# A selective scan with a feed-forward part: work moved between VectorE, ScalarE and GpSimd, and all five lists in a new order

### What does this kernel compute?

```python
proj = hidden_states @ in_proj_w.T                 # x: (8, 1024, 256), H=256, I=512
hs, gate = (proj[..., :I], proj[..., I:])
u = silu(depthwise_conv4(hs) + conv_b)
x_dbl = u @ x_proj_w.T                             # R + 2N = 64 + 32 columns
dt, Bm, Cm = rmsnorm(x_dbl[..., :R]), rmsnorm(x_dbl[..., R:R + N]), rmsnorm(x_dbl[..., R + N:])
dt = softplus(dt @ dt_proj_w.T + dt_proj_b)
h = exp(dt[..., None] * A) * h + (dt * u)[..., None] * Bm[:, :, None, :]   # for each of 1024 steps
y = (einsum('lbin,bln->bli', h_seq, Cm) + u * D) * silu(gate)
x = layernorm(x + y @ out_proj_w.T)
hidden = x @ W1 + b1
q = hidden + 0.1 * (cos(theta) * w_real + sin(theta) * w_imag) * w_imag * sin(theta + 0.1 * hidden)
out = layernorm(x + relu(q) @ W2 + b2)
```

### What does the change do?

- The normalised `dt` is made by ScalarE (a Copy with a scale) in place of VectorE. The relu, the rounding of the turns and the last operations of both layer norms go from VectorE to GpSimd.
- W1 is scaled in the setup so that the hidden value is already in turns. One value, with bias `zb`, serves the sine and the residual, W2 undoes the factor, and GpSimd's eight `zt` operations of a tile are left out. VectorE's four bias additions of a tile become one.
- The three inverse roots (two layer norms, the rms norms) are one Ln and one Exp over five columns; the convolution's bias goes into ScalarE's Silu.
- The decays have 12 slots in place of 8; of the 16 scan steps 5 in place of 11 are done whole, the others in two halves.
- All five lists have a new order; the second feed-forward product is one iteration later.

```diff
-LEAD = 6
+DSTEPS = 12
...
-WHOLE = (0, 1, 2, 4, 6, 7, 8, 9, 10, 13, 14)
-CONVS = 3
+TURNS = 0.1 * INV_2PI
+
+WHOLE = (0, 4, 13, 14, 15)
+CONVS = 4
...
+                    if t == 3 and j.on(0):
+                        exponents(j, 0, 12)
...
+                    if t == 15 and j.on(0):
+                        c_products(j, 0, 2)
+                    if t == 15 and j.on(0):
+                        c_products(j, 0, 3)
+                    if t < TS - 1 and j.on(0):
+                        spread_x(j, 0, t + 1)
+                    if t == TS - 1 and j.on(1):
+                        spread_x(j, 1, 0)
...
+                    if t == 0 and j.on(-4):
+                        ffn_down(j, -4, (2,))
+                    if t == 0 and j.on(0):
+                        exponents(j, 0, 10)
...
+                    if t == 8 and j.on(1):
+                        exponents(j, 1, 0)
...
+            def rstds(j, k):
+                if j.static + k < -AHEAD:
+                    return
+
+                act.wait_ge(s_b1, clipped(j, k - 1))
+                act.wait_ge(s_b2, clipped(j, k - 4))
+                act.wait_ge(s_red, clipped(j, k + 3))
+                act.wait_ge(s_x1, clipped(j, k - 2))
+                act.wait_ge(s_ln2, clipped(j, k - 5))
+                act.wait_ge(s_l, clipped(j, k + 2))
+                act.wait_ge(s_dtn, clipped(j, k + 2))
+                act.wait_ge(s_rstd, rounds(j, k - 1))
+                S.activation(rstd[:, :], var[:, 1:10:2], ACT.Ln, bias=eps[:, :]).then_inc(s_lv, 1)
+                act.wait_ge(s_lv, rounds(j, k))
+                S.activation(rstd[:, :], rstd[:, :], ACT.Exp, scale=-0.5).then_inc(s_rstd, 1)
...
+                    if t == 13 and j.on(3):
+                        act.wait_ge(s_rstd, rounds(j, 0))
+                        act.wait_ge(s_fs, j.count(2))
+                        S.activation(dtn[:, :], xd[:, 0:R], ACT.Copy, scale=rstd[:, 4:5]).then_inc(s_dtn, 1)
...
+            setup(V.scalar_tensor_tensor(zb[:, :], prow("b1"), TURNS, turn0[:, :], MUL, ADD))
+            setup(V.tensor_scalar(wf1[:, :, :], wf1[:, :, :], TURNS, None, MUL))
+            setup(V.tensor_scalar(wf2[:, :, :], wf2[:, :, :], 1.0 / TURNS, None, MUL))
...
+                if t == 7 and j.on(-2):
+                    dve.wait_ge(s_hm, j.count(-3, 2, 1))
+                    dve.wait_ge(s_q, j.count(-4))
+                    V.tensor_tensor(hid[:, j.slot(-2, 2), 0:MF // 2, :], G1[:, :].rearrange("p (m c) -> p m c", c=P),
+                                    zb[:, 0:MF // 2].rearrange("p (m a) -> p m a", a=1).to_broadcast([P, MF // 2, P]),
+                                    ADD).then_inc(s_hidA, 1)
...
-                    V.tensor_scalar(ot[:, slot, :], r2[:, :], st2[:, 6:7], st2[:, 8:9], SUB, MUL).then_inc(s_ln2, 1)
...
-                    V.tensor_scalar(kf[:, 0:MF // 2, :], kf[:, 0:MF // 2, :], 0.0, None, MAX)
...
-                    V.tensor_scalar(kr[:, 0:MF // 2, :], zt[:, 0:MF // 2, :], ROUND, ROUND, ADD, SUB)
...
-                    V.tensor_scalar(x1[:, :], r1[:, :], st1[:, 6:7], st1[:, 8:9], SUB, MUL).then_inc(s_x1, 1)
...
-                    V.tensor_scalar(kf[:, MF // 2:, :], kf[:, MF // 2:, :], 0.0, None, MAX).then_inc(s_act, 1)
...
-                    V.tensor_scalar(kr[:, MF // 2:, :], zt[:, MF // 2:, :], ROUND, ROUND, ADD, SUB).then_inc(s_k, 1)
...
-                    V.tensor_scalar(dtn[:, :], xd[:, 0:R], rs[:, 2:3], None, MUL)
...
-                    last = G.tensor_scalar(zt[:, m, :], hid[:, j.slot(k, 2), m, :], 0.1 * INV_2PI, turn0[:, m:m + 1], MUL, ADD)
...
+                    G.tensor_scalar(flat(kr[:, :, :]), flat(hid[:, j.slot(-2, 2), :, :]), ROUND, ROUND, ADD, SUB).then_inc(s_k, 1)
...
+                    G.tensor_scalar(x1[:, :], r1[:, :], var[:, 0:1], rstd[:, 0:1], SUB, MUL).then_inc(s_x1, 1)
...
+                    G.tensor_tensor(flat(kr[:, :, :]), flat(hid[:, j.slot(-2, 2), :, :]), flat(kr[:, :, :]), SUB).then_inc(s_f, 1)
...
+                    G.tensor_scalar(ot[:, slot, :], r2[:, slot, :], var[:, 2:3], rstd[:, 1:2], SUB, MUL).then_inc(s_ln2, 1)
...
+                        last = G.tensor_scalar(kf[:, m, :], kf[:, m, :], amp[:, m:m + 1], turn0[:, m:m + 1], MUL, SUB)
...
+                    G.tensor_scalar(flat(kf[:, :, :]), flat(kf[:, :, :]), 0.0, 1.0, MAX, MUL).then_inc(s_act, 1)
```

More of the change, by code:

```diff
@@ L76, in strip, with rounds, clipped, step_slot @@
     return 4 * (t % 4) + t // 4
+def rounds(j, k):
+    return max(j.static + k + AHEAD + 1, 0)
+def clipped(j, k, per=1):
+    return per * min(max(j.static + k + 1, 0), TILES)
+def step_slot(j, k, t):
+    return (TS * (j.static + k) + t) % DSTEPS
 def min_tile(j, k, per):
@@ L290, in body @@
                                           parts[:, i, q, :]).then_inc(m_pw, 16)
+                if j.on(-4):
+                    sp_.wait_ge(s_ln2, j.count(-4))
+                    slot = j.slot(-4, 2)
+                    for g in range(4):
+                        sp_.dma_start(out_t[bass.ds(j.tile(-4), 1), :, g, :, :].rearrange("n h b c -> (n h) b c"),
+                                      ot[32 * g:32 * (g + 1), slot, :]).then_inc(m_out[slot], 16)
             iterations(sp_, body)
@@ L356, in body @@
                 for t in range(TS):
[L357 to L389, removed]
+                    if t == 3 and j.on(0):
+                        exponents(j, 0, 12)
+                    if t == 7 and j.on(2):
                         pe.wait_ge(s_dt, j.count(2))
@@ L394, in body @@
                         last.then_inc(s_uT, 1)
-                    if t == 6 and j.on(-1):
+                    if t == 9 and j.on(0):
+                        c_products(j, 0, 1)
+                    if t == 10 and j.on(-2):
+                        up(G1[:, 2 * P:4 * P], wf1, 0, 6, 8, x1T).then_inc(s_hm, 1)
+                    if t == 11 and j.on(-1):
+                        pe.wait_ge(s_vTe, j.count(-1))
+                        out_proj(j, -1, (0, 1))
+                    if t == 13 and j.on(6):
+                        pe.wait_ge(s_xTe, j.count(6))
+                        pe.wait_ge(s_hidB, j.count(-2))
+                        up(G1[:, 0:2 * P], win, 0, 0, 2, xT)
@@ new lines, in body @@
+                    if t == 0 and j.on(-4):
+                        ffn_down(j, -4, (2,))
+                    if t == 0 and j.on(0):
+                        exponents(j, 0, 10)
+                    if t == 1 and j.on(-4):
+                        ffn_down(j, -4, (3, 4))
+                    if t == 1 and j.on(-4):
+                        ffn_down(j, -4, (5, 6))
+                    if t == 2 and j.on(-2):
+                        pe.wait_ge(s_x1, j.count(-2))
+                        pe.wait_ge(s_xTe, min_tile(j, 6, 1))
+                        for k in range(MH):
+                            last = T.transpose(G2[:, P * k:P * (k + 1)], x1[:, P * k:P * (k + 1)], ident)
+                        last.then_inc(s_x1T, 1)
@@ new lines, in body @@
+                    if t == 2 and j.on(-4):
+                        ffn_down(j, -4, (7,))
+                    if t == 2 and j.on(2):
+                        pe.wait_ge(s_fse, j.count(2))
+                        T.matmul(G0[:, :], dtT[:, :], wdt[:, :], start=True, stop=True).then_inc(s_dtp, 1)
+                    if t == 3 and j.on(0):
+                        pe.wait_ge(s_xkTe, j.count(0))
+                        pe.wait_ge(s_x1Te, j.count(-2))
+                        T.matmul(G2[:, :], xkT[:, 0, :], win[:, 0, I:2 * I], start=True, stop=False)
@@ new lines, in body @@
+                    if t == 4 and j.on(-2):
+                        pe.wait_ge(s_x1Te, j.count(-2))
+                        pe.wait_ge(s_r2, j.count(-4))
+                        up(G1[:, 0:2 * P], wf1, 0, 0, 2, x1T)
+                    if t == 4 and j.on(-2):
+                        up(G1[:, 2 * P:4 * P], wf1, 0, 2, 4, x1T).then_inc(s_hm, 1)
+                    if t == 4 and j.on(0):
+                        exponents(j, 0, 14)
+                    if t == 5 and j.on(0):
+                        T.matmul(G2[:, :], xkT[:, 1, :], win[:, 1, I:2 * I], start=False, stop=True).then_inc(s_gate, 1)
@@ new lines, in body @@
+                    if t == 6 and j.on(0):
+                        pe.wait_ge(s_v, j.count(-1))
+                        c_products(j, 0, 0)
+                    if t == 7 and j.on(0):
+                        for m in range(MI):
+                            T.matmul(Y[:, P * m:P * (m + 1)],
+                                     u[:, j.slot(0, RING), m, :], diagD[:, m, :], start=False, stop=False)
+                    if t == 7 and j.on(0):
+                        pe.wait_ge(s_cbp, j.count(0))
+                        T.matmul(Y[:, :], cbp[:, :], xt[:, j.slot(0, RING), :], start=False, stop=False).then_inc(s_cbm, 1)
@@ L396, in body @@
+                    if t == 7 and j.on(-1):
                         pe.wait_ge(s_v, j.count(-1))
@@ L400, in body @@
                         last.then_inc(s_vT, 1)
```

(163 more changed lines are left out.)

312 lines of the change are left out of this document (142 added, 170 removed).

### Where does the old version spend its time?

The page is one execution under the profiler, slowest core; times in us unless marked ns, Lnnn a source line. Parts: engine busy times, 40 slices in busy tenths (PEclk is TensorE's granted clock), DMA queues, the critical chain, the costliest instruction groups (busy, mean ns, idle before and its releaser), DMA issues.

```text
span 2574.2 us, 40549 instructions
## 1 busy us (share of the span) xinstructions
PE 2041.9 (79%) x11396; PEld 1245.3 (48%) x11396; DVE 2198.1 (85%) x4590; ACT 1849.5 (72%) x3061; POOL 1748.5 (68%) x2822
## 2 busy tenths in 40 slices
PE   1578888888888878888888887888888888887785
PEld 1334455455545545544554554555455455444444
DVE  2288998999899899989988999999998999899993
ACT  1577778777777777877777777787777778777772
POOL 0945776777677677767767767776776776777444
PEclk9689999999999999999999999999999999999997
DMA  4321332332232133223223213322322332332210
GB/s 102 60 56 36 62 56 44 56 60 46 50 62 56 38 62 59 43 54 61 54 42 62 56 41 59 60 46 50 62 53 42 62 57 43 56 56 48 42 30 9
DMA packets 96302, 134.52 MB, mean 52 GB/s; under 512 B 16781, under 2 KB 92301, under 8 KB 92622
## 3 DMA queue, kind: packets, MB, share of 16 engines
q1 hardware_dynamic: 96078, 131.93, 26.8%
HBM read 71.59 MB, written 58.72 MB: 51 GB/s over the span
## 4 chain that ended last, share of the span: by engine, by line
DVE 32%; ACT 28%; issue 21%; PE 13%; POOL 1%; DVEq 1%; DMA 0%; ACTq 0%; POOLq 0%; SPq 0%
DVE X L698 12%; DVE ah L693 11%; ACT dA L496 6%; ACT dA L503 5%; PE X L320 3%; PE G L337 3%; ACT L479 3%; ACT L537 3%; PE E L313 2%; PE Y L329 2%; ACT hid L597 2%; ACT kf L548 2%; DVE lb L785 2%; ACT u L542 2%; ACT ll L557 1%
## 5 line engine op out<-in xcount | busy, mean ns | idle before, releaser
L496 ACT ACTIVATE dA<-E 128x1024 f32<-128x1024 f32 x512 | 521.9, 1019 | 576.5 <-PE E L313 575.8
L698 DVE SCALAR_TENSOR_TENSOR X<-X,bs,ah 128x512 f32<-128x512 f32 (+1 forms) x1344 | 809.6, 624 | 47.8 <-PE X L320 4.5
L693 DVE TENSOR_TENSOR ah<-X,dA 128x512 f32<-128x512 f32 (+1 forms) x1344 | 725.5, 559 | 102.4 <-PE Y L329 24.0
L320 PE MATMUL X<-rw,selX 96*128 96x512 bf16 x1024 | 403.3, 394 | 390.5 <-DVE ah L693 384.6
L503 ACT ACTIVATE dA<-dA 128x1024 f32<-128x1024 f32 x512 | 543.8, 1062 | 9.1
L320 PEld LDWEIGHTS X<-rw,selX 96*128 96x128 bf16 x1024 | 101.4, 99 | 783.9 <-DVE ah L693 724.8
L890 POOL TENSOR_TENSOR cu<-cv 128x512 f32<-128x512 f32 x64 | 81.2, 1269 | 435.6 <-ACT u L542 435.0
L313 PE MATMUL E<-rw,selE 96*128 96x512 bf16 x1024 | 314.1, 389 | 5.6 <-DMA rw<-row_store 2.8
L828 POOL TENSOR_SCALAR zt<-hid,turn 128x128 f32<-128x128 f32 x512 | 192.1, 375 | 154.0 <-ACT hid L597 116.7
L337 PEld LDWEIGHTS G<-x1T,wf 128*128 128x128 f32 x2048 | 272.5, 194 | 37.0 <-issue 10.6
L345 PE MATMUL G<-wf,kf 128*128 128x256 f32 x1024 | 262.9, 391 | 22.0 <-DVE kf L773 17.3
(11 more groups left out here) (142 smaller groups left out, 3618.9 us busy)
## 6 DMA issues: line engine op xcount, KB each, us to landing
row_store<-parts SPq DMA_DIRECT2D x384, 128.0 KB, 2.3
rw<-row_store SPq DMA_DIRECT2D x192, 256.0 KB, 6.5
xn<-in_x SPq DMA_DIRECT2D x256, 32.0 KB
xk<-in_x SPq DMA_DIRECT2D x256, 32.0 KB
out<-ot SPq DMA_DIRECT2D x256, 32.0 KB
wf<-in_w SPq DMA_DIRECT2D x2, 1024.0 KB
rw<-a_parts SPq DMA_DIRECT2D x6, 256.0 KB, 9.6
win<-in_w_in SPq DMA_DIRECT2D x1, 1024.0 KB
```

The source lines that it names most:

```text
L320: T.matmul(X[t % 2][:, :], selX[0:ROWS, :], rw[0:ROWS, j.slot(k, 2), strip(t), :], start=True, stop=True).then_inc(s_xb, 1)
L496: S.activation(flat(dA[:, t % ASTEPS:t % ASTEPS + 2, :]), E[:, :], ACT.Exp).then_inc(s_p1, 1)
L693: V.tensor_tensor(ah[:, t % ASTEPS, c], X[(t - 1) % 2][:, c], dA[:, t % ASTEPS, c], MUL).then_inc(s_ah, n)
L698: V.scalar_tensor_tensor(X[t % 2][:, c], X[t % 2][:, c], bs[:, j.slot(0, RING), t:t + 1], ah[:, t % ASTEPS, c], MUL, ADD).then_inc(s_h, n)
```

### What were the times without the change?

| | |
|---|---|
| time, median of 3 | 2575.54 us |
| the profiled execution | 2576.03 us, span 2574.2 us |
| VectorE busy | 2198.1 us (85%) |
| TensorE busy | 2041.9 us (79%) |
| ScalarE busy | 1849.5 us (72%) |
| GpSimd busy | 1748.5 us (68%) |
| granted TensorE clock, mean share of full speed | 0.971 |

### What was expected?

VectorE, whose list holds the recurrence, was taken to bound the kernel. 2575.5 us less 341.7 us taken from its list gave 2234 us; some 16 us of new waits made 2250 us, range 2150 to 2370 us.

### Faster or slower?

New time over old: 0.9981, so close to no change.

The changed kernel takes 2571.44 us (median of 18 runs, 2569.37 to 2576.27) against 2576.66 us for the kernel before, measured with it. The ratio is 0.9981 with a 95% interval of 0.9974 to 0.9989: 0.2% faster, where 2250 us were forecast.

The account below looks back on a forecast made before the run.

Parts of the forecast that it names:

- the five groups counted in the sum: Taken from VectorE's list: dt norm 98.2 us, half the relu 69.7, half the rounding 48.3, layer norm ends 40.3 and 26.5.
- the sum: Whole kernel: 2575.5 us less 341.7 us taken from VectorE's list, including a 58.7 us wait, gives 2234 us.
- Two terms: VectorE: second halves of relu and rounding and joined bias additions saved, against six more halved steps per tile; taken as equal.
- about as much as it loses: GpSimd, busy 1748.5 us before: loses the turns, gains rounding, relu and two layer norm ends, with gain and loss about equal.
- the 32.4 us that the prediction gave a whole tile: One tile in the changed kernel: about 32.4 us, where it took 37.73 us in the steady stretch before.
- the other engines fit into it: Busy times of TensorE 2041.9 us, ScalarE 1849.5 and GpSimd 1748.5 fit into 2234 us, though with less room.
- The new waits: All four engines nearer to full: some 16 us added, such as VectorE's for the joint root near a tile's end.
- The case for a slower kernel: GpSimd's split rows, through DRAM, late for the next tile's exponents: some 6 us a tile, near 2620 us; chance of slower 0.05.

### Why was the prediction wrong?

**What held.** The prediction took VectorE, with the recurrence, to bound the kernel before. The trace fits that (VectorE busy 578.0 of the middle 640 us), and the change did take the operations out of its list. VectorE's busy time fell by 314.7 us (2198.1 to 1883.4); the five groups counted in the sum had 283.0 us. Its wait of 58.7 us before the second layer norm's end is gone too. Two terms were set equal, and nearly were: the other halves of relu and rounding and the joined bias additions saved 83.7 us, and six more steps done in halves cost 64.6.

**The step that failed.** The prediction said that GpSimd gains "about as much as it loses". It gained 567.4 us (1748.5 to 2315.9), and the sum had no term for it. Rounding, relu and two layer norm ends cost 623.4 us there. The scaling of the sine, which the prediction did not name, became 219.3 us dearer; 176 of these went when it added a negated value in place of subtracting. The turns that went away were 192.1 us, and convolution and row splitting fell by 61. So GpSimd works 36.2 us a tile, more than the 32.4 us that the prediction gave a whole tile: the step "the other engines fit into it" fails by GpSimd's work alone. What made the work dear is the pair of operations of a GpSimd `tensor_scalar`. In the kernel before, it multiplied twice or added after a multiplication. The rounding adds and subtracts, the relu takes a maximum and multiplies, and they cost some three and a half times as much as two multiplications: with these in their place, at the same size, each took 1.05 us in place of 3.66 and 3.64.

**The main cause of the outcome.** GpSimd now works 36.2 us of each 37.65 us tile (615 us busy in 640), and its list closes a ring: split rows, second layer norm end, output store, row load from DRAM, exponents on TensorE, logarithms on ScalarE, split rows. Once around takes 37.73 us in the tile looked at. That a tile before also took 37.73 us is chance: then VectorE's list was as long as the new ring is. VectorE's saved time became waiting: its idle time before adding the new input rose from 47.8 to 462.5 us. Two edits that leave every moved operation on GpSimd show the ring: adding a negated value in the sine's scaling (794 to 450 ns each) and issuing the output store behind the row loads. Together they took 2415.56 us, a ratio of 0.9375 (0.9337 to 0.9413). The first alone gave 22 us (2549.19), because the scaling runs while the rows travel, beside the ring. The second alone made the kernel slower (2611.19): the wait for the rows nearly went (303.8 to 17.0 us), but a second ring took over, from the sine's scaling, relu, rounding and first layer norm end on GpSimd through TensorE's projections to ScalarE's next sine, 39.2 us in the tile looked at. In that ring the scaling's 2.75 us a tile count in full: with the store moved, the same edit gave 196 us.

**The new waits were mis-sized.** The prediction allowed 16 us for them. VectorE's wait for the joint inverse root, which it named, is 17.9 us. The waits that its sum did not count are the row load (TensorE 303.8 us) and what follows from it.

**The other side.** The case for a slower kernel named this mechanism, split rows that come late for exponents taken two steps earlier, with about 6 us a tile and an end near 2620 us. The stall is 5.2 us in the tile looked at; with that in place of 6, the same sum (2234 us and 64 stalls) gives 2567 us, near the 2571.44 measured. The closeness is in part luck, as VectorE stands idle some 8.5 us a tile and not 5.2. So the mechanism came true, though it used up the gain and no more; it had been given a chance of 0.05. Whether the exponents' earlier place adds to the stall stays open: no run put them back.

**What the edits did not reach.** 2415.56 us is still 165 us above the forecast; the two edits brought back 156 of the 321 us that were missed. In that kernel relu and rounding are still slow on GpSimd (3.6 us each), and TensorE still waits for the first layer norm and for the rows. With relu and rounding back on VectorE and the store moved, the kernel took 2447.30 us; with the two put back alone, 2559.94, as GpSimd then waited 349.2 us for VectorE's late rounding, ahead of the store. That the rest of the forecast gain would come with cheaper forms of these two was not shown: with both made cheap by leaving the operations out, and the store not moved, two small VectorE operations took up 465 us more and the kernel took 2545.06 us.

### What carries over to other kernels?

Price an operation on its new engine by a row with the same pair of operations, not only the same shape; where no row has it, the price is open and the range must say so. When work moves to an engine that also feeds a load through DRAM, first compare its own work per tile with the tile you forecast, and then add up the ring from that engine around and back to itself, including transfers that stand ahead of the load in a queue that works in order: a ring as long as the old tile keeps the old time, however much the former bottleneck is relieved. An edit outside the ring that holds is worth little (22 us here) until that ring is shorter (196 us here), so test two together before calling either useless.

### What did the runs show of the hardware?

**GpSimd's price per pair.** For 128x1024 float32 in SBUF, multiply and multiply took 1.05 us, add and subtract 3.66, max and multiply 3.64. For 128x128 with two per-partition values, multiply and add took 0.45 us, multiply and subtract 0.79. The Trainium skill's page "GPSIMD Engine Reference", section "Engine selection", has one-input operations on GpSimd at roughly line rate. For two multiplications the runs come near that: VectorE's rounding, back in its list, took 0.41 us for each half of the same size, so 0.82 us against 1.05. The other two pairs of that size do not agree: they are slower than GpSimd's own two-input `tensor_tensor` (2.36 us).

**VectorE held up by a busy GpSimd.** With GpSimd's rounding and relu turned into fast multiplications, two small VectorE operations, `lb` (the normalised B columns) and `bc` (their product with the C columns, summed), took 5252 ns on average in place of 634, and 2960 in place of 318. The two timelines, VectorE's and GpSimd's, over one such stretch (`lb` and `bc`, and the two operations of GpSimd that began as they ended):

```profile
1333.28 5.84 DVE L850 SCALAR_TENSOR_TENSOR lb<-xd,rstd,maskB 128x128 f32<-128x128 f32 x1
...
1340.56 3.24 DVE L781 CUSTOM_DVE_ANT_0 bc<-lb,lc 128x128 f32<-128x128 f32 x1
```
```profile
1338.96 1.27 POOL L922 TENSOR_SCALAR x<-r,var,rstd 128x256 f32<-128x256 f32 x1
...
1343.64 1.25 POOL L933 TENSOR_SCALAR ot<-r,var,rstd 128x256 f32<-128x256 f32 x1
```

Each of the two VectorE operations has two inputs in SBUF and ends within 0.2 us after GpSimd starts one of its subtract-and-multiply operations (1.22 us for 256 columns). Until then GpSimd runs other operations back to back. The Trainium skill's page "SBUF — State Buffer", section "Who interferes with whom", says that a VectorE instruction with two SBUF inputs contends with a GpSimd instruction that reads SBUF; the trace agrees. That the subtract-and-multiply forms leave gaps in which VectorE gets its second input is a reading of these starts and ends, not tested by itself, and it does not cover every case. With relu and rounding back on VectorE and the store moved, a half of the relu took 3.17 to 3.18 us in each of four tiles and ended 0.2 us after GpSimd began a plain subtraction (`parts`), before which it had stood still for some 0.08 us.

**TensorE's clock after a stall.** Windows of the changed kernel (busy us and counts of each engine, then the granted clock, DMA share, GB/s) around TensorE's wait for the rows:

```profile
1320.00:1324.00 4.00, 2.31 (x15) 1.40 (x13) 4.00 (x12) 3.76 (x7) 4.00 (x8) 1.00 1.27 152
1324.00:1328.00 4.00, 0.49 (x2) 0.13 (x2) 0.74 (x2) 0.00 (x0) 4.00 (x6) 0.75 0.16 32
1328.00:1332.00 4.00, 4.00 (x17) 1.77 (x16) 1.01 (x3) 3.19 (x4) 2.50 (x3) 0.50 0.10 34
```

The granted clock falls from 1.00 (2.4 GHz) to 0.50 (1.2 GHz) around a wait of 5.2 us, and it does so in each of the three tiles from 1280 to 1400 us; the mean of the profiled run is 0.900, where it was 0.971 before. Here the fall follows from the ring and touches little of it: the two matmuls of the exponents that stand in the ring took 1.05 us. In the run with the store moved alone, the low clock lies inside the second ring: the two matmuls of the dt projection took 1.71 us there at a granted clock of 0.50, and one of them 1061 ns in the median, where it is 595 in the changed kernel. That may be a part of why moving the store alone made the kernel slower; no run tested it by itself.
